# q and k stacks built on TensorE with one-hot matrices, and score matmuls in two row halves

## The chip, the cores and the metric

One Trainium2 chip, eight cores, each running the same program on its own block of 512 tokens. The time is the device time in microseconds of the slowest core. Nothing is exchanged between cores.

## The reference, cut to what matters

A two-layer model on x of 512 tokens by 128 features a core. Every block is added to the residual. In order: a bidirectional state-space block, a mixture of eight experts, linear attention, the experts again, retention, an attention block with experts (`_L1_ffn_ref`), latent attention, and the attention block with experts once more. The four blocks that this case touches (retention, the attention block twice, latent attention) form scores per head, with 16 heads of 8 features:

```python
retention = jnp.einsum('bhsd,bhtd->bhst', q, k) * SCALING      # retention, times a decay
scores = jnp.einsum('bhqd,bhkd->bhqk', q, k) / jnp.sqrt(jnp.float32(HD))
attn_w = jax.nn.softmax(scores, axis=-1)                        # attention block
ctx = jnp.einsum('bhqk,bhkd->bhqd', attn_w, v)
scores = jnp.where(causal[None, None], -jnp.inf, scores)        # latent attention only
```

## The kernel before

The 512 tokens are cut in two lanes of 256. Each lane has its own arena in SBUF and four PSUM banks (bank 0 to 3, 512 f32 columns each). In the score stages a lane owns 8 of the 16 heads, as four pairs (a2 = 0 to 3), over all 512 tokens. `schedule()` lists the steps; every engine has a function for each kind of step, written as a generator that stops at its `yield`s. The order in which an engine issues the segments of its lanes is written out as strings of digits in `TURNS` (0 and 1 are the lanes, 2 and 3 their side flows). Within a lane the step order holds. Engines are in-order, so an instruction behind a waiting one waits too.

Scores have a contraction of only 8 features and want more than bf16 precision. So q and k (feature by token) are split in three bf16 parts (`split_first` on ScalarE, L1407; `split_rest` on VectorE, L1413 to L1423), and copies of parts are made by `split_copies` (ScalarE, L1429 and L1430) to fill six slots. The slots of q are parts (0,1,2,0,1,0), those of k are (2,1,0,1,0,0), so that a contraction over 6 slots by 8 features gives the six products that matter. For that the 8 features of one head in 6 slots must lie on 48 partitions. `stack_y` (SP's queue) does it with DMAs: `parts_out` (L1446) writes all slots to DRAM, and `gather_stack` (L1453) reads them back by head, once both lanes have landed. Rows 0 to 47 are the even head of a pair, rows 64 to 111 the odd one. There are two q stacks, one with zeros in the odd rows and one with zeros in the even rows, and one k stack whose other rows are ones; POOL fills these with memsets ahead of the gather (`stack_p`, L1436 to L1441). The attention block has a third stack of key differences (`stack_diff`). Three rows behind the 48 take the parts of the row maximum later, against the ones of the k stack.

Retention (`ret_pair_*`): scores of two heads to banks 0 and 1 (L1618), VectorE multiplies by the decay (L1648), the product meets a padded value matrix (L1634). ScalarE writes that padding (L1657, L1668) once the parts have left (its waits on `q_out` and `k_out`).

The attention blocks: `row_max` forms scores of 128 queries by all keys into a pair of banks (L1738, with a mask matmul L1741 in latent attention, L1770 in the plain blocks), ScalarE takes a relu of key differences (L1779, plain blocks), and VectorE reduces (L1751, or L1788 in the plain blocks). `max_split`, `max_rows` turn the maxima into rows and a small DMA puts them in the q stacks. Then `attend`: scores the other way round, keys by queries, for 4 key tiles (L1852, mask L1855), one exp over both banks of a pair (L1919), and value matmuls in four column quarters (L1875). These score matmuls all contract over 128 rows.

Behind the state-space scan stands `combine` (`mixed` is raised by VectorE at L986 when a lane's mix is done), then a norm, whose power of -0.5 runs on POOL (`norm_pool`, L449), and the first expert layer.

## Time and profile before

| | |
|---|---|
| median of the runs shown | 841.18 us (840.88 to 889.5) |
| the profiled execution | 834.41 us |
| its span, slowest core | 832.6 us (cores 824.0 to 832.6) |
| TensorE matmul busy | 603.8 us, 73% |
| VectorE busy | 435.3 us, 52% |
| ScalarE busy | 435.8 us, 52% |
| POOL busy | 136.4 us, 16% |
| DMA from parts to DRAM | 16 issues, 384 KB each |
| DMA from DRAM to stacks | 32 issues of 192 KB, 8 of 96 KB |

The chain that ended last passes through TensorE for 46% of the span, VectorE 20%, ScalarE 10%, POOL 8%, DMA 6% and SP's queue 2%; 8% is issue. In the page's 40 slices the stack transfers are the slices in which TensorE's digit drops while the DMA digit rises. A share of the span says little about one stage, since stages have different limits.

### The profile page before, as it was taken

How to read it: one execution, taken by the hardware profiler on the slowest of the kernel's cores; microseconds unless marked ns; L12 is line 12 of the kernel's file. 1: busy time of each engine (PE TensorE's matmuls, PEld its weight loads, DVE VectorE, ACT ScalarE, POOL GpSimd, SP SyncE). 2: the span in 40 equal slices, each digit the busy share in tenths (PEclk: the TensorE clock that was granted, in tenths of full speed). 3: DMA queues.
4: the chain of work that ended last, by engine and by line, in shares of the span. 5: the costliest groups of instructions: out<-in, count | busy, mean ns of one | idle time of the engine just before them, and what ended most of it. 6: DMA issues, size and time to landing. Idle time of an engine off the chain costs nothing.

```text
span 832.6 us, 10637 instructions; the slowest of 8 cores (824.0 to 832.6 us)
## 1 busy us (share of the span) xinstructions
PE 603.8 (73%) x3600; PEld 410.7 (49%) x3600; DVE 435.3 (52%) x1462; ACT 435.8 (52%) x841; POOL 136.4 (16%) x107
## 2 busy tenths in 40 slices
PE   4696777767985799364277879995468717786996
PEld 2455666743774377253132128983233413214996
DVE  3845688759685868746375033237380428205114
ACT  3459999711750264501367848544018427884752
POOL 1702688810001002101200000003000300000000
PEclk9655799998996789766578998998589959998999
DMA  9902224200000000310410000002200050000000
GB/s 274 313 6 70 82 82 103 70 1 1 1 1 0 0 2 13 103 63 1 143 47 4 1 1 1 2 1 82 95 3 2 1 176 15 3 1 0 1 1 14
DMA packets 26205, 36.98 MB, mean 44 GB/s; under 512 B 4568, under 2 KB 19304, under 8 KB 25768
## 3 DMA queue, kind: packets, MB, share of 16 engines
q1 hardware_dynamic: 24728, 24.27, 9.3%
q10 hardware_dynamic: 1424, 12.04, 4.5%
q8 instruction: 29, 0.48, 0.2%
q14 instruction: 24, 0.20, 0.1%
HBM read 28.68 MB, written 7.47 MB: 43 GB/s over the span
## 4 chain that ended last, share of the span: by engine, by line
PE 46%; DVE 20%; ACT 10%; POOL 8%; issue 8%; DMA 6%; SPq 2%; ACTq 0%; DVEq 0%; POOLq 0%
POOL arena L806 7%; PE bank L2037 7%; PE bank L2024 6%; PE bank L1875 5%; PE bank L1160 4%; PE bank L1852 4%; DVE arena L1788 4%; ACT arena L1919 3%; PE bank L1170 3%; DVE arena L1751 2%; DMA parts<-arena 2%; DMA arena<-parts 2%; DMA arena<-diffs 2%; PE bank L1770 2%; SPq L1453 1%
## 5 line engine op out<-in xcount | busy, mean ns | idle before, releaser
L449 POOL TENSOR_TENSOR small<-small,mhalf 128x2 f32<-128x2 f32 x30 | 21.1, 706 | 621.1 <-DVE small L436 620.9
L1919 ACT ACTIVATE arena<-bank 128x1024 f32<-128x1024 f32 (+3 forms) x96 | 83.3, 919 | 18.6 <-PE bank L1852 12.1
L806 POOL TENSOR_TENSOR arena<-arena 128x1024 f32<-128x1024 f32 x32 | 74.9, 2365 | 54.4 <-DVE arena L799 54.4
L799 DVE TENSOR_TENSOR_SCAN arena<-arena,bank 128x1024 f32<-128x1024 f32 x32 | 71.5, 2274 | 23.3 <-PE bank L746 15.8
L2053 ACT ACTIVATE arena<-bank,weights 128x256 f32<-128x256 f32 x128 | 56.8, 478 | 46.4 <-PE bank L2024 45.7
L1770 PE MATMUL bank<-arena 128*128 128x256 bf16 x256 | 41.4, 302 | 44.7 <-DMA arena<-diffs 33.8
L2024 PE MATMUL bank<-arena,weights 128*128 128x256 f32 x256 | 69.6, 401 | 2.5 <-ACT arena L2053 2.5
L2037 PEld LDWEIGHTS bank<-weights,arena 128*128 128x128 f32 x512 | 65.7, 191 | 6.5 <-issue 3.5
L2037 PE MATMUL bank<-weights,arena 128*128 128x128 f32 x512 | 66.8, 274 | 2.5 <-DVE arena L2067 2.5
L1788 DVE CUSTOM_DVE_ANT_0 arena<-bank,arena 128x256 f32<-128x256 f32 x128 | 46.9, 420 | 36.1 <-ACT arena L1779 35.4
L1852 PE MATMUL bank<-arena 128*128 128x512 bf16 (+3 forms) x192 | 53.8, 367 | 15.5 <-ACT arena L1919 15.2
L1899 DVE RECIPROCAL arena<-bank 128x16 f32<-128x16 f32 x12 | 3.1, 256 | 109.2 <-PE bank L1884 109.2
L746 PE MATMUL bank<-consts,arena 128*128 128x128 f32 x256 | 39.6, 309 | 26.4 <-DVE arena L799 23.8
L2067 DVE SCALAR_TENSOR_TENSOR arena<-bank,arena 128x128 f32<-128x128 f32 x64 | 19.5, 346 | 74.9 <-PE bank L2037 74.8
L1779 ACT ACTIVATE arena<-bank 128x512 f32<-128x512 f32 x64 | 37.0, 601 | 41.3 <-PE bank L1770 39.5
L781 ACT ACTIVATE arena<-arena 128x256 f32<-128x256 f32 x128 | 53.5, 496 | 0.0
L1770 PEld LDWEIGHTS bank<-arena 128*128 128x128 bf16 x256 | 22.5, 105 | 62.8 <-DMA arena<-diffs 34.2
L2024 PEld LDWEIGHTS bank<-arena,weights 128*128 128x128 f32 x256 | 46.2, 201 | 8.8 <-ACT arena L2053 4.2
L746 PEld LDWEIGHTS bank<-consts,arena 128*128 128x128 f32 x256 | 33.6, 162 | 31.2 <-ACT arena L781 21.4
L1185 ACT ACTIVATE arena<-arena,weights 128x256 f32<-128x256 f32 x64 | 35.9, 597 | 25.0 <-DVE arena L1196 24.8
L1852 PEld LDWEIGHTS bank<-arena 128*128 128x128 bf16 x192 | 14.3, 98 | 66.7 <-ACT arena L1919 48.8
L1875 PE MATMUL bank<-arena 128*9 128x512 f32 (+3 forms) x384 | 45.7, 551 | 0.0
(320 smaller groups left out, 1179.6 us busy)
## 6 DMA issues: line engine op xcount, KB each, us to landing
arena<-rows_dram SPq DMA_DIRECT2D x32, 256.0 KB, 3.1
weights<-in_wts ACTq DMA_DIRECT2D x1, 6612.0 KB, 33.6
parts<-arena SPq DMA_DIRECT2D x16, 384.0 KB, 3.1
arena<-parts SPq DMA_DIRECT2D x32, 192.0 KB
consts<-in_consts ACTq DMA_DIRECT2D x1, 1256.5 KB, 15.4
weights<-in_wts ACTq DMA_DIRECT2D x1, 1032.0 KB, 13.8
arena<-in_tables SPq DMA_DIRECT2D x8, 128.0 KB, 2.2
weights<-in_wts ACTq DMA_DIRECT2D x1, 960.0 KB, 10.4
```

What stands on the lines that cost most here:

```text
L746: last = pe.matmul(product(s)[:, h * T + t * P:h * T + (t + 1) * P], scaled(s, n, t)[:, h * P:(h + 1) * P], I, is_transpose=True, start=Tr ...
L781: last = a.activation(scaled(s, n, t), dx_turned(s, t), ACT.Identity, scale=rows_turned(s)[:, t, n:n + 1])
L799: v.tensor_tensor_scan(ar(s, RING + 2048 + 1024 * (n % 3), 1024), ar(s, RING + 1024 * (n % 2), 1024), product(s)[:, :], 0.0, ALU.mult, ALU ...
L806: g.tensor_tensor(BX(s, n), BX(s, n), CB(s, n).unsqueeze(1).to_broadcast([P, 2, T]), ALU.mult).then_inc(c.raises("state_c"), 1)
L1770: last = pe.matmul(to.rearrange("p (l t) -> p l t", l=LANES) if half else to, q_stack(s, par)[:, a2, qt * P:(qt + 1) * P], keys, start=Tru ...
L1788: last = v.tensor_tensor_reduce(risen(s, k)[:, par, :], bank(s, 2 * k + par)[:, TD:T], risen(s, k)[:, par, :], 1.0, -3.0e38, ALU.add, ALU. ...
L1852: last = pe.matmul(bank(s, par)[:, 0:T - q0], k_stack(s)[:, a2, kt * P:(kt + 1) * P], q_stack(s, par)[:, a2, q0:T], start=True, stop=not c ...
L1875: last = pe.matmul(bank(s, b)[32 * k:32 * k + HD + 1, q0:T], vaug(of)[:, tile, s * LANE_HEADS + 4 * q + k, :], quad_probs(s, kt, k // 2, T ...
L1919: a.activation(quad_probs(s, kt, two, n), both_banks(s, 0, n), ACT.Exp, scale=SCORE_SCALE).then_inc(c.drains(1), 1)
L2024: pe.matmul(lane_bank(s, j % 2), w("We1", e * H1 + j * P, P), ar(s, OT1, TL), start=True, stop=True).then_inc(c.fills(j % 2), 1)
L2037: last = pe.matmul(bank(s, 2)[:, t * P:(t + 1) * P], h1(s, e, j)[:, t * P:(t + 1) * P], w("We2", (e * 4 + j) * P, P), start=j == 0, stop=j ...
L2053: a.activation(h1(s, e, j), lane_bank(s, j % 2), ACT.Gelu, bias=w("be1", e * 4 + j, 1)).then_inc(c.drains(j % 2), 1)
```

## The change

The six slots and the way through DRAM are gone. Only the three parts are kept. In a build, for each lane and pair, TensorE multiplies the parts by one-hot bf16 matrices that pick head and slot and put them on the right rows: three parts by two token lanes are six matmuls for q (into bank 0), six for k (bank 1), and six of 128 columns for the differences (bank 2). ScalarE copies q (and the differences) to the stack in bf16, VectorE copies k and adds `ones_rows`, a column that is one on the rows of the maximum. `schedule()` spreads the builds: two ahead of the first row max, the others between, and 0 and 2 ahead of retention's first pair. There is one q stack now, and the score matmuls of the even and odd head contract over rows 0 to 63 and 64 to 127. In latent attention the mask matmuls stand behind both. The one-hot matrices are made once by POOL, in place of the weights W_in, when both lanes are mixed. SP's queue no longer takes part, POOL only writes the ones of the values, and retention's padding has a place of its own and waits for `normed` only. All strings of `TURNS` are rewritten.

```diff
-    retention = [("norm", 0), ("ret_in", 0), ("stack", 0)]
-    retention += [("ret_pair" if p else "ret_pair_first", p) for p in range(LANE_PAIRS)]
+    retention = [("norm", 0), ("ret_in", 0), ("stack", 0), ("stack", 2), ("ret_pair_first", 0), ("stack", 1)]
+    retention += [("ret_pair", 1), ("stack", 3), ("ret_pair", 2), ("ret_pair", 3)]
...
+        part = stacks[:2] + [largest[0], stacks[2], largest[1], ("max_split", (0, causal)), stacks[3], largest[2]]
+        part += [("max_rows_first", 0), largest[3], ("max_split", (1, causal)), ("max_rows", 1)]
...
+        def combine_p(c, s, arg):
+            if s:
+                return
+            yield
+            for k in c.lanes():
+                g.wait_ge(k.sem("mixed"), k.nth("mixed"))
+            g.memset(selectors, 0.0).then_inc(setup["zeroed"], 1)
+            yield
+            g.wait_ge(setup["zeroed"], 1)
+            by_pair = I.rearrange("p (h r a) -> p a h r", h=2, a=HP)
+            for keys, part in ((0, 0), (0, 1), (1, 0), (1, 1), (1, 2)):
+                to, first, slots_in = chosen_slots(keys, part)
+                for n in slots_in:
+                    for h in range(2):
+                        at = first + 64 * h + HD * n
+                        last = g.tensor_copy(to[:, :, at:at + HD], by_pair[:, :, h, :])
+            last.then_inc(setup["selectors_ready"], 1)
...
-        def split_copies(c, s, at, n, name, keys):
-        def stack_p(c, s, diff):
-        def parts_out(c, s, parts, into, landed):
-        def gather_stack(c, s, out_of, to):
-        def stack_y(c, s, diff):
...
+        def build(c, s, b, a2, at, n, name, keys):
+
+            for part in range(PARTS):
+                for k in c.lanes():
+                    pe.wait_ge(k.sem(name), k.past(name, PARTS - 1 - part))
+                for of in range(LANES):
+                    last = pe.matmul(bank(s, b)[:, of * n:(of + 1) * n], selector(s * LANE_PAIRS + a2, keys, part),
+                                     parts_of(of, at, n)[:, part, :], start=part == 0 and of == 0,
+                                     stop=part == PARTS - 1, skip_group_check=True)
+            return last
+
+        def stack_t(c, s, a2):
...
+            build(c, s, 0, a2, QP, TL, "q_parts", 0).then_inc(c.raises("q_built"), 1)
...
+            build(c, s, 1, a2, KP, TL, "k_parts", 1).then_inc(c.raises("k_built"), 1)
...
+                build(c, s, 2, a2, KDP, P, "diff_parts", 1).then_inc(c.raises("d_built"), 1)
+
+        def stack_s(c, s, a2):
...
+            a.copy(q_stack(s)[:, a2, :], bank(s, 0)[:, :]).then_inc(c.raises("q_stacked"), 1)
...
+                a.copy(stack_d(s)[:, a2, :], bank(s, 2)[:, 0:TD]).then_inc(c.raises("d_stacked"), 1)
+
+        def stack_v(c, s, a2):
...
+            v.tensor_scalar(k_stack(s)[:, a2, :], bank(s, 1)[:, :], ones_rows[:, 2:3], None, ALU.add).then_inc(c.raises("k_stacked"), 1)
...
-            a.wait_ge(c.sem("q_out"), c.past("q_out"))
-            a.wait_ge(c.sem("k_out"), c.past("k_out"))
-            a.wait_ge(c.sem("q_decayed"), c.past("q_decayed"))
+            a.wait_ge(c.sem("normed"), c.past("normed"))
...
                     for par in range(2):
-                        last = pe.matmul(bank(s, par)[:, 0:T - q0], k_stack(s)[:, a2, kt * P:(kt + 1) * P],
-                                         q_stack(s, par)[:, a2, q0:T], start=True, stop=not causal)
-                        if causal:
+                        last = pe.matmul(bank(s, par)[:, 0:T - q0], k_stack(s)[half(par), a2, kt * P:(kt + 1) * P],
+                                         q_stack(s)[half(par), a2, q0:T], start=True, stop=not causal)
+                    if causal:
+                        for par in range(2):
                             last = pe.matmul(bank(s, par)[:, 0:P], identb[:, :], mask_kb[:, :], start=False, stop=True)
```

The score matmuls of retention and of the row max are changed in the same way.

## Rows read from the trace of the kernel before

**Rows 1.** Busy time by windows: retention's pairs, then row-max stages up to the first exp.

```profile
core 3: us, PE busy (x) PEld busy (x) DVE busy (x) ACT busy (x) POOL busy (x), PEclk, DMA share, GB/s
359.40:378.40 19.00, 17.09 (x204) 13.60 (x204) 10.03 (x16) 0.58 (x2) 0.00 (x0) 0.76 0.09 33
417.40:447.40 30.00, 22.66 (x142) 12.27 (x142) 24.87 (x142) 20.09 (x36) 0.00 (x0) 0.85 0.07 28
426.00:447.00 21.00, 15.91 (x115) 8.80 (x113) 19.82 (x116) 16.11 (x29) 0.00 (x0) 0.99 0.01 2
592.70:622.20 29.50, 22.52 (x144) 12.35 (x144) 25.70 (x45) 1.71 (x3) 0.00 (x0) 0.75 0.06 23
683.20:712.70 29.50, 21.72 (x142) 11.80 (x142) 24.70 (x140) 19.86 (x35) 0.00 (x0) 0.90 0.08 31
```

**Rows 2.** Chain that ended last, first attention block: start us, us, what.

```profile
410.55 6.83 DMA arena<-diffs
...
417.42 1.05 PE bank L1770 x4
...
440.98 0.61 PE bank L1770 x4
```

**Rows 3.** Timeline: last split of each layer, first TensorE work behind; start us, us.

```profile
344.57 0.42 DVE L1423 TENSOR_TENSOR arena<-arena 128x256 bf16<-128x256 f32 x1
...
359.43 1.54 PE L1610 MATMUL bank<-arena 128*64 128x128 f32 x6 [8.64 <-DMA arena<-parts]
...
403.22 0.29 DVE L1423 TENSOR_TENSOR arena<-arena 128x128 bf16<-128x128 f32 x1
...
580.68 0.43 DVE L1423 TENSOR_TENSOR arena<-arena 128x256 bf16<-128x256 f32 x1
...
592.72 0.39 PE L1738 MATMUL bank<-arena 128*128 128x256 bf16 x1 [14.32 <-DMA arena<-parts]
...
670.00 0.29 DVE L1423 TENSOR_TENSOR arena<-arena 128x128 bf16<-128x128 f32 x1
...
683.21 1.89 PE L1770 MATMUL bank<-arena 128*128 128x256 bf16 x8 [16.44 <-DMA arena<-diffs]
```

**Rows 4.** Chain that ended last, one key tile of the exp loop.

```profile
464.00 1.03 ACT arena L1919
...
465.08 0.60 PE bank L1852 x2
465.68 0.98 PE bank L1875 x8
466.66 0.54 PE bank L1852 x2
467.20 0.97 PE bank L1875 x8
468.17 0.55 PE bank L1852 x2
```

**Rows 5.** Groups by line and shape: busy us, mean ns of one, idle before.

```profile
L1648 DVE TENSOR_TENSOR arena<-bank,consts 128x512 f32<-128x512 f32 x16 | 10.0, 683 | 14.9 <-PE bank L1618 14.9
...
L1420 DVE CAST arena<-arena 128x256 bf16<-128x256 f32 x16 | 9.1, 572 | 0.5
...
L1891 ACT COPY arena<-bank 105x512 f32<-105x512 f32 x12 | 7.0, 593 | 5.2 <-PE bank L1875 5.2
```

**Rows 6.** Timeline of POOL and VectorE behind the scan and ahead of a stack.

```profile
187.65 0.70 POOL L449 TENSOR_TENSOR small<-small,mhalf 128x2 f32<-128x2 f32 x1 [17.81 <-DVE small L436]
...
189.35 0.43 DVE L986 SCALAR_TENSOR_TENSOR arena<-arena 128x256 f32<-128x256 f32 x1
...
191.84 0.69 POOL L449 TENSOR_TENSOR small<-small,mhalf 128x2 f32<-128x2 f32 x1 [3.50 <-DVE small L436]
...
393.11 0.16 POOL L1436 MEMSET arena<- 128x32 f32 x1
...
393.64 1.99 POOL L1440 MEMSET arena<- 128x1024 f32 x2
...
400.85 0.29 DVE L1420 CAST arena<-arena 128x256 bf16<-128x256 f32 x1
```

More of the change, by code:

```diff
@@ L890, in gram_v @@
                 v.tensor_copy(sel8b[:, :], const("sel8")[0:3 * E, :])
+                by_half = I.rearrange("p (h n) -> p h n", h=2)[:, :, NSTACK:NSTACK + 3]
+                yield from c.after(v.tensor_reduce(ones_rows[:, 0:2], by_half, AXX, ALU.add))
+                v.tensor_tensor(ones_rows[:, 2:3], ones_rows[:, 0:1], ones_rows[:, 1:2], ALU.add).then_inc(setup["ones_rows_ready"], 1)
             v.tensor_reduce(b1_sum(s), b1, AXX, ALU.add).then_inc(c.raises("consts_ready"), 1)
@@ L989, in combine_v, with chosen_slots, selector @@
             v.scalar_tensor_tensor(flat(X[s]), lane_bank(s, 2), 0.5, flat(X[s]), ALU.mult, ALU.add).then_inc(c.drains(2), 1)
+        selectors = Wt[:, W_AT["W_in"][0]:W_AT["W_in"][0] + HP * SELECT // 2]
+        select = selectors.bitcast(BF16).rearrange("p (a n) -> p a n", a=HP)
+        def chosen_slots(keys, part):
+            if part == 2:
+                return select[:, :, 4 * P:SELECT], SHIFT, (K_SLOTS.index(2),)
+            order = K_SLOTS if keys else Q_SLOTS
+            at = (2 * keys + part) * P
+            return select[:, :, at:at + P], 0, tuple(n for n in range(SLOTS) if order[n] == part)
+        def selector(pair, keys, part):
+            if part == 2:
+                at = 4 * P + (SHIFT if keys else 0)
+            else:
+                at = (2 * keys + part) * P
+            return select[:, pair, at:at + P]
+        def combine_p(c, s, arg):
[15 more added lines that the diff above has]
+            last.then_inc(setup["selectors_ready"], 1)
         def flat(ap):
@@ L1612, in ret_pair_t @@
             yield
+            stacks_ready(c, 0)
             for k in range(2):
@@ L1617, in ret_pair_t @@
                     a2 = h // 2 - s * LANE_PAIRS
-                    last = pe.matmul(bank(s, k)[:, t * P:(t + 1) * P], k_stack(s)[:, a2, t * P:(t + 1) * P],
-                                     q_stack(s, h % 2)[:, a2, t * P:(t + 1) * P], start=True, stop=True)
+                    last = pe.matmul(bank(s, k)[:, t * P:(t + 1) * P], k_stack(s)[half(h % 2), a2, t * P:(t + 1) * P],
+                                     q_stack(s)[half(h % 2), a2, t * P:(t + 1) * P], start=True, stop=True)
                     if t == NT - 1:
@@ L1733, in row_max_t @@
                 yield
+                if i < 2:
+                    stacks_ready(c, i == 0 and a2 < LANE_PAIRS - 1)
+                    c.wait_free(2 * k)
                 c.wait_free(2 * k + 1, qt // 2)
[L1735 to L1736 removed]
                 for par in range(2):
[L1738 to L1740 removed]
+                    last = pe.matmul(bank(s, 2 * k + par)[:, 0:n], q_stack(s)[half(par), a2, qt * P:(qt + 1) * P],
+                                     k_stack(s)[half(par), a2, 0:n], start=True, stop=not causal)
+                if causal:
+                    for par in range(2):
                         last = pe.matmul(bank(s, 2 * k + par)[:, qt * P:n], identb[:, :], mask_qb[:, :], start=False, stop=True)
```

255 lines of the change are left out of this document (121 added, 134 removed).

## The prediction, made blind

> **What bounds the kernel now.** I read the page's parts first (busy shares, the 40 slices, the chain's shares), then the chain of work in order of time, then the timeline around each of its holes, and last the busy time by windows. No engine bounds the whole: TensorE is busiest, and the chain passes through TensorE, VectorE, DMA and ScalarE in turn. So each stage is read for itself. The change touches five places.
>
> The holes. Four times, once per attention-like layer (retention, attention, latent attention, attention again), the chain leaves the engines: parts of q and k go to DRAM and come back as stacks. [rows 2] shows the end of the second hole: a gather that takes 6.8 us to land, then the first score matmul. Measured from the end of the last split on VectorE to the first TensorE instruction behind it, the holes are 345.0 to 359.4 (14.4), 403.5 to 417.4 (13.9), 581.1 to 592.7 (11.6) and 670.3 to 683.2 (12.9): 52.8 us in all [rows 2, 3]. Nothing of weight runs in them.
>
> The row-max stages behind three of the holes last 30.0, 29.5 and 29.5 us up to the first exp, and VectorE is busy in 24.9, 25.7 and 24.7 us of them [rows 1]. From 426 to 447 it is busy in 19.8 of 21.0 us, 94% [rows 1]: VectorE bounds them once they run. Before that the granted clock is at its lower level, 1.2 GHz (the mean over the whole first stage is 0.85, over its last 21 us 0.99), and VectorE waits for scores [rows 1]. The stage behind the first hole, retention's pairs, is TensorE's: 17.1 of 19.0 us [rows 1].
>
> The exp loop of the two plain attentions repeats every 4.75 us per key tile: exp 1.03, scores 0.60, values 0.98, scores 0.54, values 0.97, scores 0.55, and then the exp again [rows 4]. Its path holds three score pairs of 512 columns; ScalarE has four exps to do in it, so its own bound is at most 4.1.
>
> **Part by part. The waits go, the builds come.** Two DMA round trips of each lane and layer (three with the differences) leave SP's queue, with POOL's memsets of the stacks and ScalarE's duplicate copies of the parts. All 52.8 us of holes end. Another gain comes ahead of them: while POOL's memsets run, VectorE's casts in the splits are slow. One behind them takes 0.29 us [rows 6], the mean of the 16 is 0.57 [rows 5]: 4.5 us, of which I take 4.2 as path, 0.8 to 1.2 a layer.
>
> In their place each lane and head pair gets a build: 6 matmuls of 256 columns for q, 6 for k, and 6 of 128 for the differences, then a ScalarE copy of 512 columns for q (0.59, the price of the copy in [rows 5]) and one on VectorE for k. No row has a VectorE scalar add from a 512-column bank; ScalarE's 0.59 and VectorE's 0.68 for a tensor-tensor are its bounds [rows 5]; I take 0.65, the row of its own engine being nearer. Four score matmuls of 256 columns, 1024 columns, take 1.05 us at 1.2 GHz and 0.61 at 2.4 [rows 2]; a pair of 512 columns takes the same 0.60 [rows 4]. So columns set the price, with a fixed fill once per burst. At 2.4 GHz the 3072 columns of q and k are between 1.28 us (columns by clock) and 1.83 (three times 0.61); a build is one dense run, so I take 1.4, and 0.3 more for the differences. At the lower clock it is twice that.
>
> **The row-max stages.** In step order a lane builds pairs 0 and 1 before the scores of pair 0, so four builds stand ahead of the first score. Attention one: the last split comes 1.2 us earlier, at 402.3, and q's parts of both lanes are ready 2 us ahead of it, at about 400.3; four builds of 1.7 are 6.8, some 2 more for the part at the lower clock, 0.9 for the first score and relu: VectorE's first score work at about 410. It has then done three or four of its eight k copies; 24.9 and 4.5 times 0.65 are 27.8 us, at 94% 29.6: the first exp at 439.6 against 447.4, a gain of 7.8. Attention two, by the same steps from 667.1: 706.5 against 712.7, 6.2. Latent, with builds of 1.4 from 579.2 (0.8 for the casts, and q 1.1 ahead of the last split): first score work at 587.7, then 28.6 us at 94%, 618.1 against 622.2: 4.1. TensorE's own load there is 13.6 for builds and 7 to 14 for scores, under VectorE's; ScalarE gets 0.9 us a pair on top of 20, which stays under too. That cover is thin: without it each further us on TensorE counts. Retention: TensorE has 17.1 us [rows 1] and gets 8 builds of 1.4, 11.2; 2 us go because score matmuls of two heads share the array, 2 because it starts warm; with 4 us of gaps it ends 28.3 after 344.5, at 372.8 against 378.4. I take 4.5 of this 5.6, as the padding now shares ScalarE with the copies. Sum of the four: 22.6.
>
> **Scores in two row halves.** The two matmuls of a pair now use rows 0 to 63 and 64 to 127 and different banks. Run one behind the other they still cost 0.60; run together they cost one of 512 columns plus the fill, 0.39. No row shows row halves at once, but column quarters are: the value block of eight matmuls of 512 columns takes 0.98 [rows 4], where eight in a row would need 1.7 us by columns alone. So the gain of the loop is between 0 and three times 0.21, 0.64 per key tile: 4.1 us a loop, just ScalarE's bound. Eight loops in two layers give 10.2, and the latent layer, with 62% of the columns and part of its path elsewhere, about 1.5. I take 10 of 11.7.
>
> The Trainium skill, "TensorE: Matmul & The Clock Gate" (Part 3, Packing small matmuls), has tiles in different row groups start about 4 ns apart and end together; the trace shows this of column groups only. By it alone the term is 11.7, and the total 1.7 us lower. "TensorEngine Tiling (Array Packing)" of the Trainium skill (Key Properties) speaks against: a change of tiling mode drains the engine. The loop changes shape already, and its pairs behind a value block take 0.54 to 0.55 against 0.60 behind an exp [rows 4], so the trace shows no such price on a switch; if the builds and masks paid 0.06 at each, it would be some 2 to 4 us.
>
> **The selectors.** Behind the scan POOL now clears 2624 words and makes 22 copies of 64 elements, once both lanes have "mixed". The second lane's comes at 189.8 [rows 6]. By the new order string POOL runs memset, lane 1's norm power, the copies, lane 0's power. The memset is 2.45 us (1.99 for 2048 words), so lane 1's power moves from 187.65 to 192.2, 4.6 later. A copy is between 0.16 (a memset of 32) and 0.70 (a power of two elements) [rows 6]; I take 0.16, as it computes nothing: 3.5 in all, and lane 0's power from 191.84 to about 196.4. Behind each power waits that lane's norm on VectorE, its transposes and the first expert layer, with nothing ahead. I charge 4.5; 2 if the lanes mix closer together, 16 at 0.70 a copy. The ones_rows work and the extra waits of ScalarE on builds long done cost nothing beside the gram setup and the row max.
>
> **Sum.** 22.6 + 10 - 4.5 = 28.1 us off the profiled execution's 834.4 (span 832.6 and 1.8 around it): 806.3. The median of the runs shown is 841.18, 0.81% above that execution; scaled so, 812.8.
>
> **Rivals.**
> *The halves take turns* (matmuls of the two halves don't overlap). For it: no row shows otherwise. Against it: the column quarters. The 10 us go, and TensorE's row-max load rises to about 29, level with VectorE's, some 4 more: 827. Chance 0.13.
>
> *The selectors are dear.* At 0.70 a copy the delay is 16, not 4.5: 824. For it: POOL's small operation. Against it: its memsets. Chance 0.08.
>
> *Shared banks serialise the builds*, the one that ends slower. q is built in bank 0, k in bank 1, and the same banks hold the scores; q build, ScalarE copy, k build, VectorE copy in a row are 0.7 + 0.6 + 0.7 + 0.65, 2.65 us at the higher clock. My sum leaves 52.8 + 4.2 - 22.6 = 34.4 us exposed for 32 builds, 1.08 each. At 1.95 exposed the whole gain is gone, from 2.5 on the kernel is slower by 2%; at the full 2.65 it is 864. For it: VectorE's queue is full, so a k copy waits there. Against it: two lanes alternate and q and k have different readers. Chance 0.05.
>
> *The builds hide better*: the first scores come after three builds, at the higher clock, and the stages run closer to VectorE's bound. Four stages by 3 to 4 us more: 799. Chance 0.12.
>
> My forecast, the stages moved by the sums above, holds the other 0.62, with 803 to 822 as its own range. The range takes in the halves' rival and the better one: 797 to 829. A measurement here tells about 2% from no change, 824.4 and below being faster. Faster 0.78 (forecast, better, half of the selectors' case, a bit of the halves'), same 0.17, slower 0.05.
>
> **What would show it.** Right: no idle time of TensorE on DMA in the four layers but the max rows; the first attention's exp near 36 us after its last split, not 44; a loop of 4.1 us in the exp stages, with score pairs of 0.39; VectorE near 94% busy in the row-max stages; the first norm power behind the scan after a 2.5 us memset. Wrong: pairs still at 0.54 to 0.60; TensorE idle on ScalarE or VectorE copies between builds for over 1 us a pair; POOL busy for 15 us behind the scan; the clock at 1.2 GHz through the builds.

## The result, and the profile after

The changed kernel took 791.67 us (median; 790.49 to 792.28), against 841.03 for the kernel before beside it: a ratio of 0.943, interval 0.939 to 0.947. A second run of it, beside the experiments, gave 0.941 (0.937 to 0.945). The forecast was 812.8 with a range of 797 to 829. The sign was right, but the gain was 1.7 times the one forecast, and the time lies below the range. Some executions of any of these kernels are some per cent longer because one die runs at a lower clock; the ratios leave them out.

From the page of the changed kernel: the span and the instructions, the busy shares, and three rows of the 40 slices.

```profile
span 790.5 us, 11939 instructions; the slowest of 8 cores (784.9 to 790.5 us)
PE 626.8 (79%) x4080; PEld 421.7 (53%) x4080; DVE 452.4 (57%) x1496; ACT 437.8 (55%) x847; POOL 123.1 (16%) x102
...
PE   4687876767995699794876869997889787786997
...
DVE  2952977878675877877675033118880379205214
...
PEclk9865999997896999796885998999967999798999
```

TensorE does 23 us more than before and still the span is 42.1 us shorter: the builds are there, the holes are not. In the table the span is cut at events that both traces have, with the forecast change of each stretch from the prediction's own terms (its exp-loop term of 10 is shared out as 4.25, 4.25 and 1.5). Each column is one trace; a second trace of the changed kernel differs by up to 3.1 us in a stretch (retention 79.7 us, here 82.8, from the last expert matmul of the first kind to the last value matmul; attention one up to its exp 48.1, here 50.9; the exp loops of attention two 49.2, here 46.9).

| stretch, us | before | after | change | forecast |
|---|---|---|---|---|
| start to first output projection of the scan (L826, now L831) | 176.6 | 163.7 | -12.9 | 0 |
| to first expert matmul (L1107, now L1151) | 13.9 | 17.1 | +3.2 | +4.5 |
| to last expert matmul (L1170, now L1214) | 138.0 | 135.4 | -2.6 | 0 |
| to last value matmul of retention | 49.6 | 43.4 | -6.2 | -4.5 |
| to first input projection of attention one | 16.3 | 16.3 | 0 | 0 |
| to its first exp (split, stack, row max) | 53.0 | 50.9 | -2.1 | -7.8 |
| to its first expert matmul (exp loops) | 53.1 | 49.4 | -3.7 | -4.25 |
| to first latent exp (experts, latent stack, row max) | 121.7 | 113.6 | -8.1 | -4.1 |
| to first projection of attention two (latent exp) | 39.7 | 42.2 | +2.5 | -1.5 |
| to its first exp | 50.8 | 43.1 | -7.7 | -6.2 |
| to its first expert matmul (exp loops) | 50.2 | 46.9 | -3.3 | -4.25 |
| to the end | 69.7 | 68.5 | -1.2 | 0 |
| sum | 832.6 | 790.5 | -42.1 | -28.1 |

Windows of the changed kernel that answer to [rows 1]: retention's pairs, then the row-max stages. The second and third start at VectorE's first score work, the fourth at the last split.

```profile
core 6: us, PE busy (x) PEld busy (x) DVE busy (x) ACT busy (x) POOL busy (x), PEclk, DMA share, GB/s
340.60:359.60 19.00, 18.75 (x263) 14.72 (x264) 14.45 (x23) 6.49 (x24) 0.00 (x0) 1.00 0.01 2
391.60:426.80 35.20, 25.20 (x214) 13.26 (x212) 28.28 (x150) 22.29 (x43) 0.00 (x0) 0.77 0.01 2
559.40:589.80 30.40, 26.56 (x204) 13.41 (x201) 29.08 (x51) 4.62 (x8) 0.00 (x0) 0.85 0.01 2
639.00:675.05 36.05, 28.19 (x279) 15.81 (x277) 30.20 (x150) 26.74 (x51) 0.00 (x0) 0.93 0.01 3
```

The first attention's row max has VectorE busy in 28.28 of 35.20 us, 80% where the forecast took 94%, with a mean granted clock of 0.77. The latent one has 96%. The second attention's has 84% counted from its last split, 92% (28.75 of 31.30 us) from its first score work. Two almost equal stages, attention one and two, take 50.9 and 43.1 us in one trace. The clock is the first thing to look at.

The chain that ended last, in the first attention (start us, us, what): only its three bursts of builds.

```profile
382.98 7.46 PE bank L1470 x60
...
396.56 4.13 PE bank L1470 x24
...
406.82 4.78 PE bank L1470 x30
```

Windows of 3 us in the same stage.

```profile
393.00:396.00 3.00, 1.47 (x19) 0.49 (x16) 3.00 (x18) 2.34 (x5) 0.00 (x0) 1.00 0.00 0
396.00:399.00 3.00, 2.66 (x16) 1.75 (x13) 1.84 (x12) 1.36 (x3) 0.00 (x0) 0.61 0.00 0
402.00:405.00 3.00, 1.77 (x22) 0.66 (x19) 3.00 (x16) 2.56 (x6) 0.00 (x0) 1.00 0.00 0
408.00:411.00 3.00, 3.00 (x22) 2.30 (x20) 1.86 (x13) 0.94 (x2) 0.00 (x0) 0.62 0.02 5
414.00:417.00 3.00, 1.30 (x19) 0.48 (x15) 2.57 (x15) 2.44 (x5) 0.00 (x0) 1.00 0.01 3
417.00:420.00 3.00, 2.46 (x20) 0.80 (x19) 2.63 (x17) 2.35 (x5) 0.00 (x0) 0.52 0.01 2
420.00:423.00 3.00, 2.30 (x22) 1.06 (x20) 2.53 (x17) 2.72 (x5) 0.00 (x0) 0.50 0.01 4
```

The clock falls to 1.2 GHz, rises in the burst of builds, and falls again. Each fall shown stands behind a stretch of score matmuls of half rows (393 to 396, 402 to 405, 414 to 417), in which TensorE was busy in 1.3 to 1.8 of 3 us. Behind the first two, a burst of builds begins at the lower clock, and while it runs, VectorE runs dry. The first burst of all (382.98) also runs in part at the lower clock, but no score matmul of this stage stands ahead of it. In the kernel before, the clock rose behind the hole and then stayed at 0.99 [rows 1].

TensorE's timeline in the exp loop, which answers to the loop of [rows 4]. From one exp behind its wait (442.39) to the next (446.50) it is 4.11 us.

```profile
443.47 0.39 PE L1893 MATMUL bank<-arena 64*128 64x512 bf16 x2 [0.91 <-ACT arena L1966]
443.79 1.05 PE L1917 MATMUL bank<-arena 128*9 128x512 f32 x8
444.77 0.39 PE L1893 MATMUL bank<-arena 64*128 64x512 bf16 x2
445.09 1.05 PE L1917 MATMUL bank<-arena 128*9 128x512 f32 x8
```

A pair of 64 rows each takes 0.39, as the forecast had it, behind an exp and behind a value block alike. By the Trainium skill, "TensorE: Matmul & The Clock Gate" (Part 3, Packing small matmuls), tiles in different row groups run at once; the trace agrees, with 0.39 where two in a row took 0.60. Of the drain at a change of tiling mode ("TensorEngine Tiling (Array Packing)" of the Trainium skill, Key Properties) these pairs show no price.

The groups of the new work: the builds, k's copy on VectorE, q's on ScalarE.

```profile
L1470 PE MATMUL bank<-arena,weights 128*128 128x256 bf16 (+1 forms) x480 | 61.3, 286 | 7.5 <-issue 3.0 <-DVE arena L1446 2.0 <-ACT arena L2022 1.1
L1518 DVE TENSOR_SCALAR arena<-bank,ones_rows 128x512 bf16<-128x512 f32 x32 | 23.9, 748 | 17.0 <-PE bank L1470 16.7
L1507 ACT CAST arena<-bank 128x512 bf16<-128x512 f32 x32 | 18.7, 585 | 45.9 <-PE bank L1470 45.7
```

Behind the scan, POOL's timeline, which answers to [rows 6], and two of VectorE's instructions beside the memset.

```profile
174.71 2.29 POOL L1023 MEMSET weights<- 128x2624 f32 x1 [13.87 <-DVE arena L994]
177.10 0.70 POOL L454 TENSOR_TENSOR small<-small,mhalf 128x2 f32<-128x2 f32 x1
177.75 5.28 POOL L1032 CAST weights<-consts 128x64 bf16<-128x64 f32 x22
182.99 0.69 POOL L454 TENSOR_TENSOR small<-small,mhalf 128x2 f32<-128x2 f32 x1
```

```profile
174.84 2.18 DVE L441 TENSOR_SCALAR small<-small 128x2 f32<-128x2 f32 x1
175.19 1.84 DVE L997 SCALAR_TENSOR_TENSOR X<-bank,X 128x256 f32<-128x256 f32 x1
```

The scan's stretch from the first to the last of POOL's 32 products, in the kernel before and in the changed one (columns as above).

```profile
75.60:167.50 91.90, 66.17 (x490) 61.27 (x490) 69.31 (x32) 86.43 (x186) 72.54 (x32) 0.89 0.29 86
```

```profile
79.20:158.50 79.30, 59.74 (x483) 53.56 (x484) 68.76 (x31) 76.84 (x163) 72.33 (x32) 0.98 0.61 94
```

POOL does the same 72 us of work in 79.3 us and not 91.9. No instruction of the scan is changed, only the order strings. This is most of the 12.9 us that no step of the forecast held.

### The profile page after: what moved, and what is told of

Same layout as the page of the kernel before. It is cut to its first block, busy times and chain, and to the rows that moved or that the text cites. A ratio compares the mean times of both kernels' runs of the same rounds, so it can differ in the third digit from the quotient of the medians.

```text
span 790.5 us, 11939 instructions; the slowest of 8 cores (784.9 to 790.5 us)
## 1 busy us (share of the span) xinstructions
PE 626.8 (79%) x4080; PEld 421.7 (53%) x4080; DVE 452.4 (57%) x1496; ACT 437.8 (55%) x847; POOL 123.1 (16%) x102
## 4 chain that ended last, share of the span: by engine, by line
PE 49%; DVE 18%; ACT 10%; issue 8%; POOL 8%; DMA 5%; ACTq 0%; DVEq 0%; SPq 0%; POOLq 0%
PE bank L2081 7%; PE bank L2068 7%; PE bank L1470 6%; POOL arena L811 6%; PE bank L1917 5%; ACT arena L1966 4%; DMA arena<-rows_dram 4%; PE bank L1204 3%; PE bank L1214 3%; DVE arena L1829 3%; PE bank L1893 2%; DVE arena L1178 2%; DVE arena L1792 2%; DVE small L436 1%; PE bank L1811 1%
## 5 line engine op out<-in xcount | busy, mean ns | idle before, releaser
L2097 ACT ACTIVATE arena<-bank,weights 128x256 f32<-128x256 f32 x128 | 56.7, 475 | 46.5 <-PE bank L2068 45.9
L1470 PE MATMUL bank<-arena,weights 128*128 128x256 bf16 (+1 forms) x480 | 61.3, 286 | 7.5 <-issue 3.0
L1470 PEld LDWEIGHTS bank<-arena,weights 128*128 128x128 bf16 x480 | 45.4, 106 | 21.9 <-issue 12.2
L751 PE MATMUL bank<-consts,arena 128*128 128x128 f32 x256 | 37.2, 294 | 19.9 <-DVE arena L804 14.4
L1893 PE MATMUL bank<-arena 64*128 64x512 bf16 (+3 forms) x192 | 38.6, 413 | 17.1 <-ACT arena L1966 16.8
L2068 PEld LDWEIGHTS bank<-arena,weights 128*128 128x128 f32 x256 | 46.9, 204 | 8.8 <-ACT arena L2097 4.0
L1917 PE MATMUL bank<-arena 128*9 128x512 f32 (+3 forms) x384 | 48.4, 582 | 0.0
L1893 PEld LDWEIGHTS bank<-arena 64*128 64x128 bf16 x192 | 9.3, 95 | 66.4 <-ACT arena L1966 50.0
L751 PEld LDWEIGHTS bank<-consts,arena 128*128 128x128 f32 x256 | 30.3, 151 | 26.2 <-issue 13.2
L1507 ACT CAST arena<-bank 128x512 bf16<-128x512 f32 x32 | 18.7, 585 | 45.9 <-PE bank L1470 45.7
## 6 DMA issues: line engine op xcount, KB each, us to landing
consts<-in_consts ACTq DMA_DIRECT2D x1, 1256.5 KB, 16.3
```

The costliest lines, as they stand in the source:

```text
L751: last = pe.matmul(product(s)[:, h * T + t * P:h * T + (t + 1) * P], scaled(s, n, t)[:, h * P:(h + 1) * P], I, is_transpose=True, start=Tr ...
L1470: last = pe.matmul(bank(s, b)[:, of * n:(of + 1) * n], selector(s * LANE_PAIRS + a2, keys, part), parts_of(of, at, n)[:, part, :], start=p ...
L1893: last = pe.matmul(bank(s, par)[:, 0:T - q0], k_stack(s)[half(par), a2, kt * P:(kt + 1) * P], q_stack(s)[half(par), a2, q0:T], start=True, ...
L1917: last = pe.matmul(bank(s, b)[32 * k:32 * k + HD + 1, q0:T], vaug(of)[:, tile, s * LANE_HEADS + 4 * q + k, :], quad_probs(s, kt, k // 2, T ...
L2068: pe.matmul(lane_bank(s, j % 2), w("We1", e * H1 + j * P, P), ar(s, OT1, TL), start=True, stop=True).then_inc(c.fills(j % 2), 1)
L2097: a.activation(h1(s, e, j), lane_bank(s, j % 2), ACT.Gelu, bias=w("be1", e * 4 + j, 1)).then_inc(c.drains(j % 2), 1)
```

## The experiments

Each was timed beside the kernel before, and ratios are to it. A difference to the changed kernel is the difference of two ratios, with 0.942 for the changed kernel (the two runs of it gave 0.943 and 0.941), times 841 us. An interval of a ratio is some 2 to 4 us to each side, one of a difference some 4. Traces are single executions: over the twelve traces of the changed kernel and its variants with the new order, the first output projection comes at 161.6 to 166.4 us.

### What the order strings are worth

*b_scan_order*: the kernel before with the new order for the steps ahead of the output projection (one of the strings, as an example).

```diff
-        "1010100010101011011010010110100110100110011000111000111010101001111001010110001000111010101",
+        "1101001010101011010110000101101010100110011000111000111010101001111001010110001000111010101",
```

> The kernel before, with the changed kernel's order strings for all work ahead of the scan's last output (setup, first layer, the 16 scan steps) and its own strings behind. Nothing of the stacks is touched. Theory: the first output matmul behind the scan moved from 176.6 to 163.7 us because the rewritten order keeps POOL's 32 scan products nearly gapless (first to last start 79.3 us instead of 91.9, busy 74.7 in both), so this kernel is 10 to 14 us faster than before, about 829 us. Rival: the stacks' change itself (free DMA queue, other buffers) frees the scan; then the order alone gives less than 3 us.

*a_old_scan_order*: the reverse, the changed kernel with the old order for the same steps.

> The changed kernel, with the order strings of before for all work ahead of the scan's last output. Theory (the order strings gave the scan's 12.9 us): 10 to 14 us slower than the changed kernel, 802 to 806 us, and 0.954 to 0.958 of before. Rival (the order is only a passenger): within 3 us of the changed kernel, about 792.

*b_order_to_ret*: the kernel before with the new order up to retention's input.

> The kernel before with the changed kernel's order of work for every step up to retention's input projections (scan, output projection, experts, retention input); its stacks still go through DRAM. The same with the order of the scan alone measured 3 us under the kernel before, though the first output projection came 7.4 us earlier, while the way back (the changed kernel with the old order) costs 7. Theory 1 (the order string of the experts keeps what the scan gains): 829 to 832, and the last value matmul of retention at 367 to 369 (378.1 before, 374.6 with the scan's order alone). Rival (the scan's gain is given back whatever the order of the experts is, through a lower granted clock): 834 to 837, with the value matmul at 373 or later.

| | ratio | to its base, us | first output projection at | first matmul of attention one at |
|---|---|---|---|---|
| before | 1 | | 176.6 | 394.4 |
| b_scan_order | 0.997 (0.994 to 0.999) | -3 | 169.2 | 390.9 |
| b_order_to_ret | 0.995 (0.993 to 0.997) | -4 | 165.1 | 387.6 |
| after | 0.942 | | 163.7 | 375.9 |
| a_old_scan_order | 0.954 (0.951 to 0.957) | +10 | 171.6 | 378.5 |

The reverse came out at the low end of what was expected (+10 to +14) by the ratio, and below it by the time alone (798.62 us, 7 above the first run of the changed kernel). The forward run did not (it has the rival's "less than 3", just). The scan's gain goes with the order: it comes with the new strings in the old kernel (POOL's products in 79.4 us in b_order_to_ret) and goes with the old ones in the new (91.8). Of the 12.9 us, 7.4 to 11.5 come with the strings in the old kernel and 7.9 go with them in the new one; the rest is about as large as the scatter of single traces, and no run explains it. The granted clock plays no part in it: a_sel_later, below, has the same order with 0.81 over the stretch where the changed kernel has 0.98, and takes 80.0 us. How much of it reaches the end differs: 4 us (3 to 6) in the old kernel, some 10 (6 to 13) in the new. The old kernel loses part of it behind the scan: its experts, from their first matmul to the last of the first kind (L1107), take 95.5 us and not 91.8, and the way to the first exp of attention one is 1.7 longer. But the changed kernel takes 96.0 us in those experts too, so they do not set the two kernels apart. Both expectations for the old kernel's second run missed: its time (median 832.23) lies between them, and the value matmul came at 371.4, between 369 and 373. Why the gain shrinks is not settled.

### Whether the row halves overlap, and what they are worth

*a_same_half*: both matmuls of a pair on the same rows, in retention, row max and exp loops; here the line of the exp loops.

```diff
-                        last = pe.matmul(bank(s, par)[:, 0:T - q0], k_stack(s)[half(par), a2, kt * P:(kt + 1) * P],
-                                         q_stack(s)[half(par), a2, q0:T], start=True, stop=not causal)
+                        last = pe.matmul(bank(s, par)[:, 0:T - q0], k_stack(s)[half(0), a2, kt * P:(kt + 1) * P],
+                                         q_stack(s)[half(0), a2, q0:T], start=True, stop=not causal)
```

> The changed kernel, with both matmuls of every score pair on rows 0 to 63, so that the odd head's scores are those of the even head and the output is not the reference's. Columns, counts and banks are the same; only the row half of the second matmul is not. Theory (two halves run together): score pairs of 512 columns go from 0.39 back to 0.60 us, the key tile of the exp loop from 4.11 to 4.75, and the kernel is 8 to 13 us slower, about 802. Rival (the halves take turns, the shorter pair has another cause such as half the rows): no change, within 2 us of 792.

The ratio was 0.984 (0.981 to 0.987), 35 us above the changed kernel, some three times what the theory had. A pair takes 0.60 again, as it said, but that explains about 10 of the 35. The windows of its latent exp stage show the largest single piece, 12.5 us: TensorE is busy 99% of the first 15 us, at 1.2 GHz throughout.

```profile
596.90:612.00 15.10, 14.94 (x60) 3.18 (x60) 0.59 (x4) 9.62 (x12) 0.00 (x0) 0.50 0.01 3
596.90:651.60 54.70, 49.62 (x291) 13.90 (x291) 7.20 (x33) 27.18 (x41) 1.68 (x4) 0.66 0.00 1
```

This stage takes 42.2 us in the changed kernel (clock 0.86) and 39.7 in the kernel before (1.00). So this run is no clean undoing of the halves: a matmul of 64 rows run alone is a new case, and a costly one. By the Trainium skill, "TensorE: Matmul & The Clock Gate" (Part 1, The HAM clock gate), the clock follows how busy TensorE has been; here an engine that the trace shows 99% busy stays at 1.2 GHz, so busy time as the trace counts it does not decide alone.

To split the effect, the same rows in the exp loops alone (a_same_half_exp) and in retention and the row max alone (a_same_half_max), beside a second run of the changed kernel:

> The changed kernel again, on the chip of the three beside it: 789 to 793, with the exp stages of the first attention, the latent one and the second attention at about 49, 42 and 47 us as in its first trace. If the latent stage or the clock in it differs from the first trace by more than 3 us, the differences between single traces are scatter and not the edits.

> The changed kernel with both score matmuls of a pair on rows 0 to 63 in the exp loops only; retention and row max keep the two halves. Odd heads get the even heads' scores, so the output is off. With the same edit everywhere the time rose by 32 us, and its trace has 4.3, 12.5 and 7.7 us of it in the three exp stages. Theory A (each exp stage is slower by its own serial pairs, the latent one most, where TensorE is then busy all the time at 1.2 GHz): +20 to +26, so 811 to 818. Rival B (the latent exp stage is slow only because the row max ahead of it loaded TensorE more and left it at the lower clock): only the columns count, +9 to +13, 800 to 805.

> The complement: both score matmuls of a pair on rows 0 to 63 in retention and in the row max, and the two halves kept in the exp loops. The exp takes a scale a thousand times smaller so that wrong maxima can't overflow it; the output is off. Theory A: the row-max stages have VectorE to hide most of it, +5 to +9, so 796 to 801. Rival B: the lower clock that it leaves behind costs as much again in the latent exp stage, +17 to +23, 808 to 815.

The second run of the changed kernel gave 0.941, with exp stages of 49.4, 41.6 and 49.2 us, the last 2.3 longer than in the first trace. The other two gave 0.969 (0.965 to 0.974) and 0.952 (0.949 to 0.956): 23 and 9 us above the changed kernel, as theory A had it. In a_same_half_exp, the latent exp stage takes 49.2 us at 0.74. In a_same_half_max, attention one up to its exp:

```profile
374.70:425.70 51.00, 45.38 (x307) 31.43 (x306) 37.41 (x172) 30.05 (x61) 0.00 (x0) 0.77 0.01 2
```

The clean undoing is *a_full_rows*, in which all score matmuls contract 128 rows as before the change; again the line of the exp loops.

```diff
-                        last = pe.matmul(bank(s, par)[:, 0:T - q0], k_stack(s)[half(par), a2, kt * P:(kt + 1) * P],
-                                         q_stack(s)[half(par), a2, q0:T], start=True, stop=not causal)
+                        last = pe.matmul(bank(s, par)[:, 0:T - q0], k_stack(s)[:, a2, kt * P:(kt + 1) * P],
+                                         q_stack(s)[:, a2, q0:T], start=True, stop=not causal)
```

> The changed kernel with every score matmul contracting all 128 rows of the stacks, as the kernel before does, so that both matmuls of a pair use the whole array (they add two heads' scores, the exp takes a scale a thousand times smaller, and the output is off). It undoes the halves alone and keeps the builds on TensorE. If a pair of 64 rows in one half costs what a pair of 128 rows does, 820 to 828 like the kernel with the same half everywhere. If full rows differ (the granted clock in the latent exp stage stayed at its upper level with full rows in the kernel before, and was 0.66 with one half), 803 to 812.

Its ratio is 0.947 (0.938 to 0.955): 4 us above the changed kernel, with the rest between 3 below and 11 above. It is far from a_same_half, though its pairs take 0.60 as well. Both expectations (803 to 812, 820 to 828) were too high. Its first attention up to the exp, and two windows of 3 us in it:

```profile
374.30:420.50 46.20, 38.04 (x307) 28.30 (x306) 36.78 (x172) 29.29 (x60) 0.00 (x0) 0.95 0.01 2
396.00:399.00 3.00, 2.92 (x30) 2.32 (x28) 2.00 (x8) 2.35 (x5) 0.00 (x0) 1.00 0.00 0
402.00:405.00 3.00, 2.95 (x29) 2.40 (x30) 3.00 (x19) 1.76 (x4) 0.00 (x0) 1.00 0.03 5
```

Its three bursts of builds on the chain:

```profile
381.28 5.76 PE bank L1470 x60
...
393.31 2.47 PE bank L1470 x24
...
402.05 3.29 PE bank L1470 x30
```

The same builds take 11.5 us on the path, not 16.4. The stage takes 46.2 us where the changed kernel took 50.9 in one trace and 48.1 in the other. 45.2 was forecast. Not all of this is the rows' doing: 1.7 us of the builds lie in the first burst, ahead of any score matmul. The changed kernel's second trace has that burst in 5.76 us too, and its three bursts in 13.6, so the rows are worth some 2 us there.

Is it the rows, or only that pairs side by side leave TensorE idle for longer? In a_same_half_max TensorE is busy in 45.38 of 51.00 us, 89%, more than in a_full_rows (38.04 of 46.20, 82%), and its clock is 0.77 against 0.95. In windows of 3 us the two kinds part at one place: a_same_half and a_full_rows are both busy in 3.00 of 3 us from 383 to 386 and from 386 to 389, then in 2.28 and 2.13 of 3 from 389 to 392, and in the next 3 us a_same_half is at 0.50 and a_full_rows at 1.00. So idle time does not explain it.

Last, full rows in retention and the row max alone, and in the exp loops alone:

> The changed kernel with full rows (all 128) in retention's scores and in the row max, and the two halves kept in the exp loops. It adds two heads' scores, the exp takes a scale a thousand times smaller, and the output is off. Theory (half-filled rows are what lets the granted clock fall in the row-max stages, and the halves lose there and gain in the exp loops): the first attention's stage from attn_in to exp 45 to 47 us with the clock at 0.9 or more, its exp stage 49 to 50, the whole 781 to 787. Rival (what the halves save in columns is worth as much in the row max as the clock costs): 789 to 793.

> The complement: full rows in the exp loops alone, the two halves kept in retention and the row max (scale a thousand times smaller, output off). Theory: the exp stages of the two plain attentions are as in the kernel before, 53 and 50 us against 49 and 47 to 49, the row-max stages as in the changed kernel with its lower clock: +7 to +13, 798 to 804. Rival (full rows bring the clock back in the exp stages too and so cost nothing): 789 to 794.

*a_full_max*, in its window of the same stage:

```profile
379.30:425.60 46.30, 36.44 (x307) 27.14 (x306) 36.85 (x173) 29.27 (x61) 0.00 (x0) 0.98 0.01 2
```

The clock of the eight cores over 36 us of this stage agrees on every core: 0.93 to 1.00 in a_full_max and 0.95 to 1.00 in a_full_rows, against 0.75 to 0.84 and 0.78 to 0.85 in the two traces of the changed kernel, 0.72 to 0.83 in a_full_exp, and 0.81 to 0.83 in a_same_half_max. With full rows the clock stays up in this stage; with half rows it falls. The stage is shorter as the theory had it, but the whole is not: 0.942 (0.939 to 0.945), the rival's time. The other stages show no gain: over 30 us of the latent row max the clock is up as well (0.93 to 1.00, against 0.78 to 0.90), but the stretch from attention one's experts to the first latent exp takes 114.1 us, where the changed kernel took 113.6 and 115.0, and attention two up to its exp 43.5, where it took 43.1 and 42.6. Retention takes 84.1 us from the first kind of expert matmul to its last value matmul, against 82.8 and 79.7, but a_full_rows, with the same rows there, takes 82.7, so what the halves are worth in retention is not shown. a_full_exp gives 0.950 (0.947 to 0.954), 7 us above the changed kernel, at the low end of its theory. So the halves gain 7 us (some 3 to 11) in the exp loops, and nothing that can be told from zero (4 us either way) in the row-max stages and retention together. In attention one what they save in columns they lose in clock.

### Whether TensorE's builds or VectorE bound the row max

*a_double_builds* issues each build twice, *a_third_builds* one part of three:

```diff
+            for part in range(PARTS):
+                for of in range(LANES):
+                    last = pe.matmul(bank(s, b)[:, of * n:(of + 1) * n], selector(s * LANE_PAIRS + a2, keys, part),
+                                     parts_of(of, at, n)[:, part, :], start=part == 0 and of == 0,
+                                     stop=part == PARTS - 1, skip_group_check=True)
```

```diff
             for part in range(PARTS):
                 for k in c.lanes():
                     pe.wait_ge(k.sem(name), k.past(name, PARTS - 1 - part))
-                for of in range(LANES):
-                    last = pe.matmul(bank(s, b)[:, of * n:(of + 1) * n], selector(s * LANE_PAIRS + a2, keys, part),
-                                     parts_of(of, at, n)[:, part, :], start=part == 0 and of == 0,
-                                     stop=part == PARTS - 1, skip_group_check=True)
+            for of in range(LANES):
+                last = pe.matmul(bank(s, b)[:, of * n:(of + 1) * n], selector(s * LANE_PAIRS + a2, keys, 0),
+                                 parts_of(of, at, n)[:, 0, :], start=of == 0,
+                                 stop=True, skip_group_check=True)
```

> The changed kernel with every build of q, k and the differences issued twice into the same bank (the second pass overwrites the first with the same values). The builds are 480 matmuls and 61.3 us of TensorE busy time in the profile after, so this adds about 61 us of TensorE work, most of it at 0.29 us a matmul. Theory 1 (the builds and the score matmuls of the row-max stages bound these stages, because the granted clock falls to 1.2 GHz in them): nearly all of the added time shows, +35 to +55 us on 791.7, so 827 to 847, and the first attention's stage from attn_in to exp grows from 51 to 62 or more. Rival (as in the prediction: VectorE bounds the row-max stages, and only the three or four builds ahead of each first score, and retention's, are on the path): +15 to +28 us, 807 to 820, the first attention's stage grows by 4 to 6.

> The changed kernel with one part of three in every build: the 4 matmuls of a build that bring the second and third part are left out, so q and k carry only their leading bfloat16 part and the output is coarser. All waits, copies, splits and banks stay. It takes some 41 of the 61.3 us of build matmuls away. Theory 1 (TensorE bounds the row-max stages): -18 to -28 us, 764 to 774. Rival (VectorE bounds them): only what stands ahead of the first scores and in retention goes, -6 to -13 us, 779 to 786.

The ratios are 0.994 (0.990 to 0.997) and 0.936 (0.933 to 0.939): 44 us more and 5 us less. Of 61 us added nearly three quarters show, of 41 taken away an eighth. The first is theory 1's number, the second is under both, nearer to the rival's: each theory holds on its own side. That fits builds which lie just at the edge of VectorE's cover. In a_third_builds the clock of attention one is lower still, and the stage is shorter all the same, for TensorE has slack:

```profile
370.40:415.60 45.20, 32.08 (x212) 14.85 (x210) 36.70 (x173) 29.38 (x61) 0.00 (x0) 0.65 0.01 2
```

45.2 us is the length that the prediction's VectorE-bound sum gave for this stage (439.6 less 394.4), but by misses that cancel: with a third of the builds VectorE's first score work comes 5.4 us behind the last split and not 7.7, and it is then busy in 87% of the time (28.23 of 32.60 us from 383.0), not 94%. Further on there is no such gain: the stretch from attention one's experts to the first latent exp runs at 0.81 and takes 115.4 us, no less than in the changed kernel.

*a_kcopy_act* takes k's copy off VectorE (the wait on the build moves with it):

```diff
+            a.activation(k_stack(s)[:, a2, :], bank(s, 1)[:, :], ACT.Identity, bias=ones_rows[:, 2:3]).then_inc(c.raises("k_stacked"), 1)
...
-            v.tensor_scalar(k_stack(s)[:, a2, :], bank(s, 1)[:, :], ones_rows[:, 2:3], None, ALU.add).then_inc(c.raises("k_stacked"), 1)
```

> The changed kernel with k's copy out of its bank on ScalarE (an activation that adds the same column) and no longer on VectorE (32 of 0.75 us, 24 us in all). Output unchanged. If VectorE bounds the row-max stages (the prediction's step), the first attention's stage loses 3 to 6 us, the three together 8 to 12, and the time is 780 to 784. If TensorE with its lower clock bounds them, VectorE's relief is worth nothing and the time is 789 to 794; later still if the copies wait in ScalarE's queue behind relus.

Both theories missed the size: 0.957 (0.955 to 0.959), 13 us slower; only the last clause had the direction. VectorE's busy time fell by 21 us, and the row-max stages of the two plain attentions are 3 to 6 us longer each (54.0 and 46.5). In attention one's chain the copy stands twice on ScalarE, 0.69 us each, where the changed kernel's has it twice on VectorE, 0.66 each, so the copies themselves don't make up the 3 us; what does is not shown. The run loads ScalarE as it relieves VectorE, so it does not tell what VectorE's relief alone is worth.

### The selectors

*a_sel_later* moves POOL's memset and copies behind both lanes' norm powers. The step becomes a side flow of POOL, and its digits in the string move:

```diff
-        "0101101023010101010110101100001011010110100100110010110001010111100010101010",
+        "0101101023010101010110101100001011010110101022110010110001010111100010101010",
```

> The changed kernel, with the clearing and the 22 copies of the one-hot matrices behind both norm powers on POOL instead of ahead of them. Theory: from the scan's output to the first expert matmul is 17.1 us with the selectors and was 13.9 before; they stand on the path there, so this is 2 to 4 us faster, 788 to 790. Rival: the clearing also holds VectorE while it runs (two of its small operations took 2.18 and 1.84 us beside it), and does so wherever it stands: then it is within 1.5 us of 792.

0.945 (0.942 to 0.947): no gain, as the rival had it. The second norm power starts at 177.52 and not at 182.99, 5.5 us earlier, and yet the first expert matmul comes only 0.7 us earlier, 180.1 against 180.8, of which 0.3 stand ahead of the stretch. So the wait behind POOL is not what makes that stretch 3.2 us longer than before. Whether the memset's hold on VectorE is (the rival's mechanism) was not tested by itself.

No run beat the changed kernel by what can be measured but a_third_builds, which leaves part of the computation out.

## Why the prediction was wrong, step by step

Against the profiled execution (834.4) the forecast sum was 28.1 and the change 42.1, and 14.0 of the 21.1 us of error lie there. The other 7 are the last step: the sum was scaled by 1.0081 from one execution to the median, and the changed kernel's profiled execution lies at its median (792.28 to 791.67).

**The step that failed: what was left out of the sum.** The order strings were rewritten, and the prediction has no term for any stretch ahead of the selectors. That stretch was put at nothing without a reason. -12.9 us came there in the first trace, and the order strings alone are worth some 10 us (6 to 13) at the end (a_old_scan_order). The other stretches without a term, the first experts and the end, gave 3.8 more. The stretches that have a term gave 25.4, with 28.1 forecast.

**The holes** all ended, as forecast: in the changed kernel no stack goes through DRAM, and the first VectorE score work of attention one comes 7.9 us behind the last split, 7.7 forecast.

**The row-max stages** had the wrong cover. VectorE's load in attention one was 28.28 us (27.8 forecast), although k's copy took 0.75 and not 0.65, outside both bounds. The term that failed is "at 94%": it was 80% there, since the clock fell in mid-stage. The first exp comes 43.1 us behind the last split, near the 44 that the prediction gave as the old figure and not near its 36. The prediction charged 2 us for the lower clock at the start and took the upper one from there, from [rows 1]. It did name this, "the clock at 1.2 GHz through the builds", as a sign of being wrong, and warned that the cover was thin. Attention two gained 7.7 against 6.2 and the latent stretch 8.1 against 4.1, and the reason is the step ahead of the first score: from the last split to VectorE's first score work it takes 4.9 and 4.0 us, where the sums give 7.7 and 7.4. Behind it, attention two takes 31.3 us (29.7 by the sum) and the latent stage 30.4, just the sum's figure. Retention gained 6.2 against 4.5. So the four together gave 24.1, 22.6 forecast: close, by misses that cancel.

**The exp loops.** Pairs of 0.39 and a period of 4.11 are what was forecast. (The 10.2 is sixteen key tiles of 0.64, eight in each layer, and not eight loops of 4.1.) The term of 10 was too large: the three exp stages gave 3.7, 3.3 and -2.5, sum 4.5 (3.7, 1.0 and -1.9 in the second trace), and the undoing in the loops alone costs 7. A price in clock was missing, most clearly in the latent stage: it was to gain 1.5 and takes 42.2 and 41.6 us at 0.86 and 0.83, where the kernel before took 39.7 at 1.00, and the two kernels with full rows there took 40.4 and 40.6.

**The selectors.** The stretch grew by 3.2 (4.5 forecast): the memset took 2.29, each copy 0.24 and not 0.16; POOL's order was the one forecast. That the size is near is luck: a_sel_later shows that the wait behind POOL, which the term priced, hardly moves the first expert matmul.

**The rivals.** "The halves take turns" is refuted by the pairs of 0.39. Its kernel, a_same_half, lands by its ratio on 827, the rival's number, but by way of the clock. "Selectors dear" and "shared banks" did not come. "Builds hide better" has the first scores after fewer builds and a time of 799; the first part came in attention two and the latent stage, but its four stages were to give 12 to 16 us more and gave 1.5 more.

## What to carry to other kernels

When a change rewrites a hand-made order of work, the stretches that it does not otherwise touch need a term of their own with a range; here that was the largest single piece. Where one engine hides another's new work, ask what the cover is worth at each of TensorE's two clocks, for work that is hidden at the one stands on the path at the other. Filling half the rows saved time here only in the exp loops, and it cost the clock in the row max; to test such a packing, undo it with full rows, not with half rows in turn.

## What was not expected of the hardware

The granted clock depends on more than TensorE's busy time: 0.50 at 99% busy with half-row matmuls one at a time between value blocks (15 us in a_same_half), 0.93 to 1.00 over the first attention's row max with full rows, 0.72 to 0.85 with halves in pairs, 0.81 to 0.83 with half rows one at a time though TensorE is then busiest. Full rows don't hold it everywhere: at the start of a_full_rows' first exp stage (425 to 428) it is 0.50 with TensorE busy in 2.79 of 3 us. What quantity decides it was not measured.

A VectorE instruction on 2 elements took 2.18 us beside POOL's memset of 2624 words, and the next one, of 256 elements, 1.84; beside no memset they take 0.19 and 0.41 in the same stretch of the trace. Each was seen once.
